# State-space stage: TensorE's spread at the third tile of a group, its sums one tile later

**Profiler page.** How to read it: one execution, slowest core, us unless ns; L and a number is a source line. 1 busy time by engine, 2 the same in 40 slices (tenths; PEclk the granted TensorE clock), 3 DMA queues, 4 the chain that set the end, 5 groups by cost and what they waited for, 6 DMA issues and landing times. The chain is left out here.

```text
span 8311.1 us, 93030 instructions
## 1 busy us (share of the span) xinstructions
PE 6520.0 (78%) x25353; PEld 3068.8 (37%) x25353; DVE 5161.9 (62%) x6712; ACT 3369.8 (41%) x5974; POOL 4274.6 (51%) x2638
## 2 busy tenths in 40 slices
PE   7889999877777577777777777777678687669997
PEld 3444444434455322222222222222223222446665
DVE  6666666636411178887888878888888888431113
ACT  2334444442000155555555555556555555211111
POOL 3221222200122277787877778777877788223333
PEclk8999999988778788888888888888888788679999
DMA  4222233313234333333333333332333233222224
GB/s 89 60 54 52 60 63 63 58 52 99 73 91 100 84 86 86 72 88 78 94 78 76 81 84 90 90 75 73 93 75 98 65 89 75 93 57 47 56 58 107
DMA packets 416599, 636.78 MB, mean 77 GB/s; under 512 B 62534, under 2 KB 227718, under 8 KB 413766
## 3 DMA queue, kind: packets, MB, share of 16 engines
q1 hardware_dynamic: 377110, 569.68, 27.7%
q0 software_dynamic: 38960, 60.97, 4.0%
HBM read 489.85 MB, written 147.10 MB: 77 GB/s over the span
## 5 line engine op out<-in xcount | busy, mean ns | idle before, releaser
L1540 POOL TENSOR_TENSOR ss_h<-ss_h,ss_C 128x1024 f32<-128x1024 f32 x1024 | 2404.0, 2369 | 602.4 <-ACT ss_hs L1605 252.1
L1594 ACT ACTIVATE ss_ps_e<-ss_dtr,ss_A 128x512 f32<-128x512 f32 x2048 | 1375.0, 688 | 831.2 <-DVE ss_h L1721 523.9
L1721 DVE TENSOR_TENSOR_SCAN ss_h<-ss_ps_e,ss_hs,ss_h 128x512 f32<-128x512 f32 x1024 | 1250.8, 1269 | 266.7 <-ACT ss_ps_e L1594 264.6
L1721 DVE TENSOR_TENSOR_SCAN ss_h<-ss_ps_e,ss_h 128x512 f32<-128x512 f32 x1024 | 1186.2, 1206 | 283.5 <-ACT ss_ps_e L1594 282.0
L403 ACT ACTIVATE at_pt<-at_psT 128x512 f32<-128x512 f32 (+3 forms) x1536 | 711.8, 490 | 1063.0 <-PE at_psT L575 798.4
L1774 PE MATMUL ss_ps_r<-ss_dtu,ss_rep 128*128 128x512 f32 x768 | 537.2, 788 | 750.1 <-DVE ss_h L1706 540.8
L1788 PE MATMUL ss_ps_y<-ss_h,ss_sel 128*32 128x512 f32 x4096 | 993.1, 627 | 12.7 <-POOL ss_h L1540 12.4
L1706 DVE TENSOR_TENSOR ss_h<-ss_ps_r,ss_B 128x2048 f32<-128x2048 f32 x384 | 871.0, 2268 | 133.2 <-PE ss_ps_r L1774 68.0
L457 DVE TENSOR_REDUCE at_mx<-at_ring 128x1 f32<-128x512 f32 (+3 forms) x1536 | 783.7, 552 | 210.4 <-PE at_ring L548 128.7
L1548 POOL TENSOR_TENSOR ss_h<-ss_dur,ss_B 128x1024 f32<-128x1024 f32 x256 | 598.1, 2359 | 241.7 <-PE ss_ps_y L1788 235.8
L545 PE MATMUL at_ring<-at_Ks,at_Qs 96*128 96x512 bf16 (+3 forms) x1536 | 516.6, 351 | 62.9 <-DVE at_mx L457 52.4
(11 more groups left out here) (240 smaller groups left out, 9184.3 us busy)
## 6 DMA issues: line engine op xcount, KB each, us to landing
ss_dtr<-ss_scr_dt SPq DMA_DIRECT2D x512, 256.0 KB, 4.8
ss_B<-ss_scr SPq DMA_DIRECT2D x128, 256.0 KB, 5.0
ss_scr_dt<-ss_upad SPq DMA_DIRECT2D x128, 256.0 KB, 2.0
ss_dur<-ss_scr_du SPq DMA_DIRECT2D x512, 64.0 KB
ss_C<-ss_scr SPq DMA_DIRECT2D x256, 128.0 KB, 6.0
at_scr<-at_parts SPq DMA_DIRECT2D x32, 768.0 KB, 3.9
at_Qs<-at_scr SPq DMA_DIRECT2D x192, 128.0 KB, 4.8
at_Ks<-at_scr SPq DMA_DIRECT2D x192, 128.0 KB, 7.0
```

Source lines behind the costliest of these rows:

```text
L1540: nc.gpsimd.tensor_tensor(x, x, C4[:, 2 * half:2 * half + 2], ALU.mult).then_inc(S["g_ok"], 1)
L1594: nc.scalar.activation(ps_e[:, m % E], dtr[:, k % 2, G % GB], ACT.Exp, scale=A[:, d, G, n:n + 1]).then_inc(S["exp_ok"], 1)
L1721: nc.vector.tensor_tensor_scan(x, ps_e[:, m % E], x, hs[:, G, n:n + 1] if s % CH else 0.0, ALU.mult, ALU.add).then_inc(S["h_ok"], 1)
```

**Old kernel.**

- time of the kernel, median: 8317.23 us
- profiled execution, its own time: 8312.88 us
- its span: 8311.1 us, 93030 instructions
- mean granted TensorE clock: 0.856
- busy, whole span: PE 6520.0, VectorE 5161.9, GpSimd 4274.6, ScalarE 3369.8 us
- stretch 3200 to 7000 us (inside the state-space stage, 29 chunks): PE 2858.08, VectorE 3106.58, GpSimd 2998.63, ScalarE 2119.43 us busy; clock 0.84
- ScalarE's waits for the dt transfer in that stretch: 259.2 us, 28 times
- VectorE's waits for ScalarE's exponentials in it: 507.5 us, 253 times

**Reference program.**

```python
u = silu(conv(u) + conv_b)
x_dbl = u @ xproj_w.T
dt = softplus(x_dbl[..., :16] @ dt_w.T + dt_b)
dA = exp(dt[..., None] * A)
dBu = dt[..., None] * Bm[:, :, None, :] * u[..., None]
def step(h, ins):                       # over the tokens
    dA_t, dBu_t, C_t = ins
    h = dA_t * h + dBu_t
    y = einsum('bdn,bn->bd', h, C_t)
    return h, y
y = (y + u * D) * silu(z)
out = y @ out_w.T
```

**Modification.** The spread that stood at the first step of a group (m % 4 == 0) stands at the third (m % 4 == 2), for the same group as before. The sum of two groups that stood at m % 8 == 6 stands at m % 8 == 7, with the shift changed by one so that it sums the same two groups. The work in the tables keeps its steps; within a step `main` comes first.

```diff
                 def main(b, s, m):
-                    ahead, behind = shifted(b, s, m, 2 * QN), shifted(b, s, m, -14)
-                    if m % QN == 0 and ahead and (m // QN + 2) % GB != GB - 1:
+                    ahead, behind = shifted(b, s, m, 2 * QN), shifted(b, s, m, -15)
+                    if m % QN == 2 and ahead and (m // QN + 2) % GB != GB - 1:
                         spread(ahead[0], ahead[1], ahead[2] // QN)
-                    if m % (2 * QN) == 6 and behind:
+                    if m % (2 * QN) == 7 and behind:
                         sum_n(behind[0], behind[1], behind[2] // QN)
```

**After the run.** The edit saved 1.4% of the run time.

| | before | after |
|---|---|---|
| time, median of 4 runs each | 8320.72 us | 8209.11 us (8198.7 to 8217.71) |
| ratio after / before, with 95% interval | | 0.9864 [0.9842, 0.9887] |
| profiled execution: its time, its span | 8312.88, 8311.1 us | 8208.87, 8207.1 us |
| first scan to last scan (starts) | 2947.4 to 7121.7 = 4174.3 us | 2979.4 to 7018.9 = 4039.5 us |
| VectorE's scans waited for exponentials, whole span | 546.5 us, 268 times | 359.3 us, 167 times |

The last four rows and the stretch between the scans isolate the state-space stage. That stretch fell by 134.8 us, the span by 104.0: the first scan began 32.0 us later, in code that did not change. Between 1500 and 2900 us the granted clock was 0.82 before and 0.80 after, and over all the kernels here the first scan began anywhere from 2901.8 to 2979.4 us.

The account below looks back on a forecast made before the run. VectorE was taken to set the pace (3106.6 us busy of 3800). Terms 2.2 + 2.0 - 0.5 = 3.7 us a chunk, over 31 chunks about 115 us, gave 8317 - 115 = about 8200 us, between 8120 and 8290.

Parts of the forecast that it names:

- The dt term: Last dt product (step 45) put ahead of its spread (46): ScalarE's and VectorE's waits shrink, gaining 2.2 us a chunk.
- The convolution term: Last convolution (step 29) put ahead of the spread at 30: ScalarE's wait and VectorE's next gap shrink, gaining 2.0 us a chunk.
- the spread at step 10: Spread now behind a z product that waits for ScalarE to copy sz; charged as a loss of 0.5 us a chunk.
- The rival way to a slower kernel: dt transfer swallows both gains, z wait delays step 10's spread some 2 us a chunk: about 8380 us; slower, chance 0.07.

**Why the prediction was right, and which of its steps missed.**

**What sets the pace.** The forecast took VectorE as the engine that sets the pace in the state-space stage and read its idle time as time in which ScalarE's exponentials were late. That held. VectorE's busy time stayed (5161.9 and 5160.8 us over the span), and its scans' waits for exponentials fell from 546.5 to 359.3 us. The kernel went from 8320.72 to 8209.11 us (forecast: 8200).

**The main cause.** In the kernel before, the last dt product and the last convolution of the coming chunk stood in TensorE's program behind a spread, and the spread waited for VectorE to empty the one PSUM buffer that spreads are written to; ScalarE waited for those two products and brought its exponentials late. With these two products moved ahead and every spread and sum left alone, the kernel took 8196.58 us against 8318.29 (ratio 0.9860 [0.9832, 0.9889]), the change's whole gain within the intervals, and the stretch from first to last scan fell by 118.1 of the change's 134.8 us. The Trainium skill, "TensorE: Matmul & The Clock Gate", section "The mechanism", states that matmuls start and end strictly in program order; the trace agrees: in the kernel before TensorE waited 4.68 us to begin a spread at 4488.67 us, and the dt product behind it, which needed nothing of that spread, began at 4490.68. The granted clock from 3200 to 7000 us was 0.84 before, 0.85 with the change and 0.85 with the two products moved alone; what that hundredth gave is not isolated.

**The dt term: 2.2 us a chunk, right.** Over 31 chunks that is 68 us; moved alone the dt product gave 62.9 us of time (8318.29 - 8255.39) and 67.6 of the stretch from first to last scan. ScalarE's waits for dt products went from 166.1 to 2.5 us. The forecast that the chunk's end takes part of it back held too, in that same kernel: ScalarE's wait for the dt transfer grew from 298.0 to 341.2 us, and VectorE's waits summed over steps 0 to 3 from 125.2 to 165.5 us, against 91.0 us won behind the soft-plus (steps 48 to 55, 96.6 to 5.6). The rest that was won (23.5 us at step 48) is VectorE waiting less for a sum.

**The convolution term: 2.0 us a chunk, 62 us, about right.** Added to the dt product it gave 50.5 us of stretch and 58.8 of time (8255.39 - 8196.58). Moved alone it gave 63.0 us of time but only 30.4 of stretch. VectorE's waits for exponentials at step 34, behind the SiLU, fell by the same amount in both kernels (114.8 to 60.1, and 114.9 to 60.1 us), so the difference lies at other steps; its cause stays open. The forecast read about 2.5 us of ScalarE's wait in one chunk as the spread; ScalarE's waits for convolutions fell by only 39.2 us over all chunks (470.1 to 430.9), 1.3 us a chunk. VectorE's gain at step 34, 54.7 us or 1.8 us a chunk, is what bears the term out.

**The step that missed: only the spread at step 10 was charged, 0.5 us a chunk, about 15 us.** The forecast held that VectorE needs a spread only after three further scans, about 4.8 us, and that the tight one is at step 10, behind a z product. The slack was read too long: in these traces 4.80 us is the length of four scans, and three took 3.63. VectorE's products at step 12 waited 9.9 us for that spread over all chunks (0 before), 0.3 us a chunk, so the size charged for it was about right. But inside the stage the waits for spreads rose by 74.3 us in all. Of the rise, 31.6 us stand at step 20 and 14.3 at step 28; another 13.5 stand at step 32, but 12.9 of that came with the convolution moved and the spreads left early. At step 20 the delay is that of one kind of chunk. In the last chunk of a batch the u products wait for ScalarE to copy the transposed input, and the change puts two of them ahead of the spread at 18. Timeline of the kernel after, there:

```profile
4410.58 5.40 PE L1825 MATMUL ss_ps_a<-ss_xnT,ss_inwu 128*128 128x512 f32 x8 [1.90 <-ACT ss_xnT L1621]
...
4415.82 1.02 PE L1774 MATMUL ss_ps_r<-ss_dtu,ss_rep 128*128 128x512 f32 x2
...
4416.97 2.29 DVE L1706 TENSOR_TENSOR ss_h<-ss_ps_r,ss_B 128x2048 f32<-128x2048 f32 x1 [4.54 <-PE ss_ps_r L1774]
```

VectorE's product waited 4.54 us. Such chunks come seven times with a batch still to follow; VectorE's products at steps 12 to 23 waited 5.3 to 5.6 us for spreads in each. They make up half of the 74.3 us.

**Gains that the forecast left out.** With the last dt product and the last convolution put back behind their spreads, the changed kernel still took 8269.26 us against 8318.29, with a stretch 24.6 us shorter. The forecast gave nothing for the u products (the first matmuls of the coming chunk) nor for the second convolution. The first u product had waited behind the spread of step 12, and ScalarE for it, just ahead of a table load; the second behind a sum. Moving these two alone gave 25.9 us of stretch (time ratio 0.9974 [0.9948, 0.9999]), but of VectorE's 81.1 us of waiting for exponentials at steps 12 to 22 it took only 22.4, where the change took 62.7. Moving the third alone gave 3.4 us of stretch, and on top of dt and convolution it gave -2.5, so nothing that can be told from zero. The second convolution's part (waits at step 31, 18.4 to 0.8 us) is read from the traces; no run moved it alone. The total of the forecast came out near in part by luck: these gains and the late spreads, both missed, have opposite signs.

**The rival way to a slower kernel** was that the dt transfer swallows the gains while late spreads cost 2 us a chunk. ScalarE's waits for the transfer rose by 46.6 us (344.6 - 298.0), not by all that was won. VectorE's added waits for late spreads, 74.3 us over 31 chunks, come to 2.4 us a chunk at most, so the price that the rival set on late spreads was near, but most of it stands at other steps than the one it named. It did not make the kernel slower because the gains, those left out among them, were larger.

**What stays open.** What the late spreads cost by themselves. A kernel with the last dt product, the last convolution and the first two u products moved, and all spreads left early, had a stretch of 4034.4 us, only 5.1 under the change. In it 59.5 us less of waiting for spreads came with 52.7 us more of waiting for exponentials, most of that where the third u product and the second convolution still stood behind their spreads. No run moved those two as well.

**What to carry to other kernels.**

When an engine runs its queue in order, look at what stands behind each of its waits, not only at what it waits for: here the spread was in no hurry (in one chunk VectorE took it up 4.57 us after TensorE began it), but the product behind it was. Put work that another engine already waits for ahead of a wait whose result is wanted late, and check that the work so moved has no wait of its own in some chunks. When a stage is under study, time the stage from its own first and last instruction too; here the untouched code ahead of the stage moved by 77.6 us between two kernels, more than the 67.6 that the dt product gave.

**What the runs showed of the hardware.**

TensorE's clock changes what the same instructions cost in code that nobody touched. Up to the first scan the kernels carry out the same instructions, and that scan began at 2901.8 us in the profile of the kernel with dt and convolution moved, and at 2979.4 in the change. From 0 to 1500 us both had a granted clock of 0.91; from 1500 to 2900 the first had 0.85 and the second 0.80. The first line of each pair below is the stretch up to the first scan, the second that from 1500 to 2900 us (start:end, us, busy and count of PE, PEld, DVE, ACT, POOL, then clock, DMA share, GB/s), of the kernel with dt and convolution moved and then of the change:

```profile
0.00:2901.80 2901.80, 2337.62 (x12885) 1238.46 (x12885) 1477.94 (x3028) 867.90 (x1908) 596.81 (x701) 0.88 0.31 73
1500.00:2900.00 1400.00, 1013.34 (x4861) 622.09 (x4858) 520.47 (x1020) 302.37 (x695) 228.92 (x260) 0.85 0.32 83
```

```profile
0.00:2979.40 2979.40, 2418.41 (x12885) 1286.95 (x12885) 1477.71 (x3028) 869.06 (x1908) 599.11 (x701) 0.85 0.31 71
1500.00:2900.00 1400.00, 1053.50 (x4775) 654.41 (x4774) 514.17 (x1002) 269.97 (x649) 218.66 (x246) 0.80 0.32 81
```

The same 12885 matmuls were busy for 80.8 us longer at the lower clock, while the busy times of VectorE, ScalarE and GpSimd differ by less than 3 us each. The first scan came 77.6 us later, which is more than half of the 134.8 us under study, and why the stretch of the scans is worth its own column. Why the clock differed between these two runs is not shown.
